# A two-norm attention and mixture-of-experts layer: earlier scales in the first normalisation, outputs written into the tile of x, low-rank inputs made seven slices ahead, and first sums copied by ScalarE

**Profile.** The page is one execution under the profiler, slowest core; times in us unless marked ns, Lnnn a source line. Parts: engine busy times, 40 slices in busy tenths (PEclk is TensorE's granted clock), DMA queues, the critical chain, the costliest instruction groups (busy, mean ns, idle before and its releaser), DMA issues.

```text
span 4625.2 us, 76924 instructions; the slowest of 8 cores (4610.2 to 4625.2 us)
## 1 busy us (share of the span) xinstructions
PE 4215.2 (91%) x25216; PEld 1645.4 (36%) x25216; DVE 2410.2 (52%) x3087; ACT 2596.1 (56%) x3032; POOL 631.3 (14%) x780
## 2 busy tenths in 40 slices
PE   4888889999998989999979888899999999899998
PEld 2322222333333434444433222223333344343443
DVE  5544443344446666767652444432334366666676
ACT  2688889888882222222226888898888711111121
POOL 2423222100000101111112222221000000000110
PEclk8999999999999999999999999999999999999999
DMA  5244632001114464545430000020011143636453
GB/s 135 49 70 69 89 45 65 15 24 42 42 60 168 140 184 148 182 151 182 142 119 8 10 6 6 6 55 1 15 37 38 59 157 129 190 129 196 134 188 122
DMA packets 106390, 417.41 MB, mean 90 GB/s; under 512 B 15840, under 2 KB 15840, under 8 KB 95968
## 3 DMA queue, kind: packets, MB, share of 16 engines
q0 software_dynamic: 62272, 287.69, 22.5%
q1 hardware_dynamic: 43744, 124.81, 8.6%
HBM read 416.48 MB, written 72.88 MB: 106 GB/s over the span
## 4 chain that ended last, share of the span: by engine, by line
PE 71%; DVE 8%; issue 8%; ACT 7%; DMA 4%; POOL 1%; DVEq 0%; ACTq 0%; SPq 0%; POOLq 0%
PE ps L819 17%; PE ps L699 10%; PE ps L726 8%; PE ps L850 8%; PE ps L731 7%; PE ps L645 5%; ACT r L959 4%; PE ps L713 3%; PE ps L757 2%; PE ps L825 2%; DVE r L1189 2%; PE ps L834 2%; DVE r L1187 2%; PE ps L865 2%; ACT r L922 2%
## 5 line engine op out<-in xcount | busy, mean ns | idle before, releaser
L959 ACT ACTIVATE r<-ps 128x1024 bf16<-128x1024 f32 x2048 | 1971.2, 1026 | 308.8 <-PE ps L713 143.7
L819 PE MATMUL ps<-r 128*128 128x512 bf16 x4096 | 938.6, 383 | 55.3 <-DVE r L1312 44.3
L731 PE MATMUL ps<-r 128*64 128x512 bf16 x4096 | 793.5, 380 | 56.3 <-DVE r L1189 56.3
L726 PE MATMUL ps<-r,ones 128*64 128x512 bf16 x4096 | 814.7, 391 | 24.4 <-DVE r L1187 20.7
L699 PE MATMUL ps<-r 64*128 64x512 bf16 x4096 | 750.8, 383 | 89.7 <-ACT r L959 77.5
L993 ACT ACTIVATE r<-ps 128x512 f32<-128x512 f32 x256 | 152.8, 597 | 830.8 <-PE ps L825 827.4
L819 PEld LDWEIGHTS ps<-r 128*128 128x128 bf16 x4096 | 401.6, 99 | 545.0 <-issue 77.9
L850 PE MATMUL ps<-r 128*128 128x512 bf16 x2048 | 486.8, 381 | 1.6 <-DVE r L1277 1.6
L576 POOL DMA_DIRECT2D r<-wfb x256 | 135.2, 528 | 2570.4 <-PE ps L834 1536.8
L997 ACT ACTIVATE r<-ps 128x512 f32<-128x512 f32 x256 | 152.9, 597 | 546.5 <-PE ps L865 525.9
L699 PEld LDWEIGHTS ps<-r 64*128 64x128 bf16 x4096 | 195.5, 93 | 739.2 <-issue 738.7
(11 more groups left out here) (127 smaller groups left out, 3657.4 us busy)
## 6 DMA issues: line engine op xcount, KB each, us to landing
r<-wfb POOLq DMA_DIRECT2D x256, 608.0 KB, 4.6
r<-w2b POOLq DMA_DIRECT2D x64, 1024.0 KB, 7.2
r<-x SPq DMA_DIRECT2D x96, 512.0 KB, 5.7
wfb<-wf POOLq DMA_DIRECT2D x32, 608.0 KB, 5.6
ssp<-r SPq DMA_DIRECT2D x32, 512.0 KB, 2.9
r<-ssp SPq DMA_DIRECT2D x32, 512.0 KB, 6.7
out<-r SPq DMA_DIRECT2D x32, 512.0 KB, 3.9
w2b<-w POOLq DMA_DIRECT2D x8, 1024.0 KB, 14.3
```

The costliest lines, as they stand in the source:

```text
L726: e.matmul(acc[1][64 * h:64 * h + 64, :], ones64, att[t % 4][:, 512 * h:512 * (h + 1)], start=(c == 0), stop=(c == NT - 1))
L731: mm = e.matmul(acc[0][64 * h:64 * h + 64, :], vb[:, D * c + 128 * p + 64 * h:D * c + 128 * p + 64 * h + 64], att[t % 4][:, 512 * h:512 * ...
L819: e.matmul(pair(r)[:, 512 * br:512 * (br + 1)], w[:, D * br + 128 * c:D * br + 128 * (c + 1)], nx[n][:, :, c, :], start=(c == 0), stop=False)
L959: e.activation(att[t % 4], pair(r), AF.Exp).then_inc(pair_free[r % 3], 2)
```

**Old kernel.**

| what | value |
|---|---|
| time, median of 3 runs | 4638.71 us (4632.9 to 5027.94) |
| the profiled execution's own time | 4626.99 us |
| span of its slowest core | 4625.2 us (cores 4610.2 to 4625.2) |
| granted TensorE clock, mean by core | 0.983 to 0.986 |
| PE (TensorE) busy | 4215.2 us, 91% |
| ACT (ScalarE) busy | 2596.1 us, 56% |
| DVE (VectorE) busy | 2410.2 us, 52% |
| POOL (GpSimd) busy | 631.3 us, 14% |
| DMA | mean 90 GB/s |
| chain that ended last | PE 71%, DVE 8%, issue 8%, ACT 7%, DMA 4% |

**Task.**

```python
xn = layernorm(x)                               # first normalisation
# attention half, on xn
h = layernorm(xn) * ln_w + ln_b                 # 16 heads of 64
q, k, v = h @ Wq + bq, h @ Wk + bk, h @ Wv + bv
q, k = l2norm(q), l2norm(k)
state = q
for _ in range(2):
    state = softmax(state @ k.T) @ v
s = xn + state @ Wo + bo
# experts half, on xn: F = 4096, E = 8 experts of rank R = 16, top 2
nx = xn * rsqrt(mean(xn * xn) + 1e-6) * norm_w
weights = normalised top-2 of softmax(nx @ gate_w.T)
h1 = nx @ w1.T + 2 * (nx @ a1[e]) @ b1[e]       # per chosen expert e
h3 = nx @ w3.T + 2 * (nx @ a3[e]) @ b3[e]
act = silu(h1) * h3
out_e = act @ w2.T + 2 * (act @ a2[e]) @ b2[e]
g = silu(sum over e of weights[e] * out_e)
out = x + s * g
```

**Patch.**

- First normalisation (batch 0): ScalarE runs `scales` two tiles ahead and `experts_in` one tile ahead of the eviction, where it ran them one tile ahead and in the same step.
- Output: the last addition writes into the tile of `x` (`xf`, now three buffers), and the store leaves from there. A first sum no longer waits for a store of `outacc`, but for the last addition of that tile; a load of `x` waits for the store three tiles earlier.
- The first sums of each chunk are copied out of PSUM by ScalarE between its two Silu instructions, and no longer by VectorE.
- The low-rank inputs of chunks 1 to 3 are made by TensorE at the end of slice 25 of the chunk before, and selected by VectorE at the start of slice 26, into doubled buffers; they were made and selected in slice 0 of their own chunk.
- The three parts of the normalisation of batch 1 stand at slices 6, 7 and 1 of 8, where they stood at 0, 2 and 3.

```diff
-    xf = [r1(24576 + 4096 * n, D, F32) for n in range(2)]
+    xf = [r1(24576, D, F32), r1(28672, D, F32), r3(27648, D, F32)]
...
-                    e.dma_start(out=out_h[b, 128 * (i - 2):128 * (i - 1), :], in_=outacc[(i - 2) % 4]
-                                ).then_inc(out_st[(i - 2) % 4], 16)
+                    e.dma_start(out=out_h[b, 128 * (i - 2):128 * (i - 1), :], in_=xf[(i - 2) % 3]
+                                ).then_inc(out_st[(i - 2) % 3], 16)
                 e.dma_start(out=sf[i % 2], in_=ssp[b, i]).then_inc(sf_ld[i % 2], 16)
-                e.dma_start(out=xf[i % 2], in_=x_h[b, 128 * i:128 * (i + 1), :]).then_inc(xf_ld[i % 2], 16)
+                if i >= 3:
+                    tile_out(e, b, i - 3)
+                e.dma_start(out=xf[i % 3], in_=x_h[b, 128 * i:128 * (i + 1), :]).then_inc(xf_ld[i % 3], 16)
...
+            def low_rank_in(tc):        # the 16 matmuls that stood in slice 0
...
-                    if f == 0:
...
+                    if fl == 0:
+                        low_rank_in(0)
...
+                    if f == NF - 7 and tc + 1 < NQ:
+                        low_rank_in(tc + 1)
...
                 scales(0, 0)
+                scales(0, 1)
+                experts_in(0, 0)
                 for i in range(NT):
                     if i + 1 < NT:
-                        scales(0, i + 1)
-                    experts_in(0, i)
+                        experts_in(0, i + 1)
+                    if i + 2 < NT:
+                        scales(0, i + 2)
                     if i >= 2:
                         values_out(0, i - 2)
                     evict(0, i)
...
+                wl = fl - LAG
+                if 0 <= wl < NFQ and wl // KG % 8 == 0:
+
+                    ro = rot["O", b, wl]
+                    e.wait_ge(o_mm, NFQ * b + wl + 1)
+                    if wl >= NF:
+                        e.wait_ge(z_f, NT * b + 4 * (wl // NF - 1) + wl % KG + 1)
+                    e.activation(outacc[wl % KG], pair(ro), AF.Copy).then_inc(pair_free[ro % 3], 2)
...
-                    if fl % 8 == 1:
-                        experts_in(b + 1, fl // 8)
+                    if fl == 1:
+                        experts_in(b + 1, 0)
+                    if fl % 8 == 7 and fl // 8 + 1 < NT:
+                        experts_in(b + 1, fl // 8 + 1)
...
+            def select(tc):             # the five VectorE operations that stood in slice 0
...
+                    if fl == 0:
+                        select(0)
+                    if f == NF - 6 and tc + 1 < NQ:
+                        select(tc + 1)
...
-                    e.tensor_tensor(o, o, xf[i % 2], ALU.add).then_inc(z_f, 1)
+                    e.wait_ge(xf_ld[i % 3], 16 * (dx_before[i % 3] * b + i // 3 + 1))
+                    e.tensor_tensor(xf[i % 3], o, xf[i % 3], ALU.add).then_inc(z_f, 1)
...
-                    if g % 8 == 0:
-                        if g >= 8:
-                            e.wait_ge(out_st[tt], 16 * (NQ * b + g // 8))
-                        e.tensor_copy(outacc[tt], pair(ro)).then_inc(pair_free[ro % 3], 2)
...
-                    if b + 1 < NB and fl % 8 in (0, 2, 3):
-                        next_norm(b + 1, fl // 8, (0, None, 1, 2)[fl % 8])
+                    if b + 1 < NB:
+
+                        i = fl // 8
+                        if fl in (0, 1, 3):
+                            next_norm(b + 1, 0, (fl + 1) // 2)
+                        if fl % 8 >= 6 and i + 1 < NT:
+                            next_norm(b + 1, i + 1, fl % 8 - 6)
+                        if fl % 8 == 1 and i >= 1:
+                            next_norm(b + 1, i, 2)
```

More of the change, by code:

```diff
@@ L110, in rotation_order @@
             if fl < NQ * NF:
-                if fl % NF == 0:
-                    use("R", b, fl // NF)
+                if fl == 0:
+                    use("R", b, 0)
                 use("H", b, fl)
@@ L115, in rotation_order @@
                 use("O", b, fl - LAG)
+            if fl < NQ * NF - NF and fl % NF == NF - 7:
+                use("R", b, fl // NF + 1)
             if b + 1 < NB and fl < NQ * NF:
@@ L251, in build_program @@
     act = [[r4(16384 + 2048 * j + 1024 * n, 512, BF16) for n in range(2)] for j in range(2)]
-    trs = [r4(20480 + 1024 * br, 512, BF16) for br in range(2)]
-    trd = [r4(22528 + 1024 * br, 512, BF16) for br in range(2)]
+    trs = [[r4(20480 + 1024 * br, 512, BF16) for br in range(2)], [r4(32768 + 1024 * br, 512, BF16) for br in range(2)]]
+    trd = [[r4(22528 + 1024 * br, 512, BF16) for br in range(2)], [r4(39936, 512, BF16), r3(31744, 512, BF16)]]
     mex = [[r4(24576 + 4096 * n + 2048 * j, 512, F32) for j in range(2)] for n in range(2)]
-    mexd = r4(32768, 512, F32)
     rt = [r4(34816 + 2048 * j, 512, F32) for j in range(2)]
+    mexd = rt[0]
     rrs = r4(38912, 512, BF16)
@@ L359, in build_program @@
     sf_ld = [sem("sf_ld0"), sem("sf_ld1")]
-    xf_ld = [sem("xf_ld0"), sem("xf_ld1")]
-    out_st = [sem(f"out_st{n}") for n in range(4)]
+    xf_ld = [sem(f"xf_ld{n}") for n in range(3)]
+    out_st = [sem(f"out_st{n}") for n in range(3)]
     NX = 2 * NU * NT
@@ L366, in build_program, with tile_out @@
     dx_before = [6, 5, 5]
+    def tile_out(e, b, i):
+        e.wait_ge(out_st[i % 3], 16 * (dx_before[i % 3] * b + i // 3 + 1))
     def tile_stored(e, b, i):
@@ L448, in sp_program @@
             for i in range(NT):
-                n = NT * b + i
                 tc = i // 4
                 if i >= 2:
-                    e.wait_ge(z_f, n - 1)
-                    e.dma_start(out=out_h[b, 128 * (i - 2):128 * (i - 1), :], in_=outacc[(i - 2) % 4]
-                                ).then_inc(out_st[(i - 2) % 4], 16)
+                    e.wait_ge(z_f, NT * b + i - 1)
+                    e.dma_start(out=out_h[b, 128 * (i - 2):128 * (i - 1), :], in_=xf[(i - 2) % 3]
+                                ).then_inc(out_st[(i - 2) % 3], 16)
                 e.dma_start(out=sf[i % 2], in_=ssp[b, i]).then_inc(sf_ld[i % 2], 16)
-                e.dma_start(out=xf[i % 2], in_=x_h[b, 128 * i:128 * (i + 1), :]).then_inc(xf_ld[i % 2], 16)
+                if i >= 3:
+                    tile_out(e, b, i - 3)
+                e.dma_start(out=xf[i % 3], in_=x_h[b, 128 * i:128 * (i + 1), :]).then_inc(xf_ld[i % 3], 16)
                 if i % 4 == 3 and tc < 2:
@@ L463, in sp_program @@
                 e.wait_ge(z_f, NT * b + i + 1)
-                e.dma_start(out=out_h[b, 128 * i:128 * (i + 1), :], in_=outacc[i % 4]).then_inc(out_st[i % 4], 16)
-        for n in range(4):
-            e.wait_ge(out_st[n], 16 * 4 * NB)
+                e.dma_start(out=out_h[b, 128 * i:128 * (i + 1), :], in_=xf[i % 3]).then_inc(out_st[i % 3], 16)
+        for n in range(3):
+            e.wait_ge(out_st[n], 16 * dx_before[n] * NB)
     def pool_program(e):
@@ L489, in scaled @@
                 if b >= 1 and j == 1:
-                    for n in range(4):
-                        e.wait_ge(out_st[n], 16 * 4 * b)
+                    for i in range(NT - 3, NT):
+                        tile_out(e, b - 1, i)
                     e.wait_ge(z_f, NT * b)
@@ L795, in pe_program @@
                 out_project(d, 1)
+            def low_rank_in(tc):
+                r = rot["R", b, tc]
+                e.wait_ge(nx_ld[tc % 2], 16 * (2 * b + tc // 2 + 1))
+                take(e, r)
+                for br, at in enumerate((a1t, a3t)):
+                    for c in range(ND):
+                        mm = e.matmul(pair(r)[:, 512 * br:512 * (br + 1)], at[:, 128 * c:128 * (c + 1)],
+                                      nx[tc % 2][:, :, c, :], start=(c == 0), stop=(c == ND - 1))
+                    mm.then_inc(r_mm, 1)
             for fl in range(NFQ + LAG):
@@ L825, in pe_program @@
                         e.matmul(pair(r)[:, 512 * br:512 * (br + 1)], w[:, 2048 + 128 * br:2048 + 128 * (br + 1)],
-                                 trs[br], start=False, stop=True).then_inc(h_mm, 1)
+                                 trs[n][br], start=False, stop=True).then_inc(h_mm, 1)
                 if 1 <= fl <= NFQ:
@@ L865, in pe_program @@
                         e.matmul(pair(r)[:, 512 * br:512 * (br + 1)], w[:, 2048 + 128 * br:2048 + 128 * (br + 1)],
-                                 trd[br], start=False, stop=True, skip_group_check=True).then_inc(h_dl, 1)
+                                 trd[n][br], start=False, stop=True, skip_group_check=True).then_inc(h_dl, 1)
+                    if f == NF - 7 and tc + 1 < NQ:
+                        low_rank_in(tc + 1)
                     if b + 1 < NB:
@@ L993, in act_program @@
                     e.activation(silu[0], pair(r)[:, 0:512], AF.Silu).then_inc(h_s0, 1)
+                wl = fl - LAG
[5 more added lines that the diff above has]
+                    e.activation(outacc[wl % KG], pair(ro), AF.Copy).then_inc(pair_free[ro % 3], 2)
+                if fl < NFQ:
                     e.wait_ge(h_dl, 2 * fg + 1)
@@ L997, in act_program @@
```

(41 more changed lines are left out.)

**After the run.** Run time went down by 0.67%.

The change made the kernel faster by 0.7%: the ratio of the times is 0.9933 (95% interval 0.9904 to 0.9962). That is about 31 us of 4635; the prediction had put the gain at 62 us and the time at 4577 us.

The account below looks back on a forecast made before the run. TensorE, busy 91% of the span, was taken as the bound, so only its idle time could be won back. 27 + 4 + 21 + 15 = 67 us, less 5 for new waits, gave 62 us: 4577 us, range 4552 to 4606.

Parts of the forecast that it names:

- The experts of batch 1: Experts of batch 1: no first sum waits for a store, about 27 us back, plus 4 us of slow clock.
- The experts of batch 0: Experts of batch 0: less VectorE lateness, 15 of 44 us PSUM-pair waits and 6 of 8 for activations, together 21 us.
- The first normalisation: First normalisation: with the experts' input a tile earlier, VectorE and TensorE set the pace instead of GpSimd, 15 us.
- New waits: 5 us taken off the gain for ScalarE's copy ahead of the second Silu and loads of x behind stores.
- The strongest way to the other side: Transpose and logits slices, first sums: PSUM pairs held longer, 2 us in each of 32, giving 4650 us, not faster.

**Why the prediction was wrong.**

The direction was right, the size was not: 62 us forecast, 31 us measured. The main cause is in the experts of the second sequence (batch 1): the waits for stores that the change removes came from loads that SyncE issues at the end of a chunk, four slow loads of routing rows above all, and with these left in place TensorE waits 18.2 us for weights there, where it had waited 28.0 us for activations. Moving the loads takes another 33 us off the changed kernel. What each step forecast, and what the stages show on the slowest cores:

**The experts of batch 1: 31 us forecast, 8.8 measured. This step failed.** It read the 15.7 us that VectorE waited for a store, and the 28.0 us that TensorE then waited for activations, as the price of the rule that a first sum of a chunk is copied only when the store from its tile has ended. It counted 27 us of these waits as won, and 4 us of slow clock behind them. The rule was only where the lateness showed. The cause was the four loads of routing rows (256 KB each, a median of 22.8 us to landing) that SyncE issues at the end of a chunk, among the output tiles' stores and loads: behind them the DMA engines are 0.85 to 0.98 busy at 139 to 176 GB/s for some 15 us. With the rule gone the weight slices were late instead, by 9.3 and 9.0 us, with the clock at 0.50, its 1.2 GHz level, in the first of these stalls. Runs settle it:

- With the output part of the change alone in the old kernel, the 28.0 us of waits became 4.0 us for activations and 16.5 us for weights, and the stage gained 6.2 us.
- SyncE also loads the next tokens (1 MB) there. With the token and routing loads moved ten and fifteen slices into the next chunk, the changed kernel had no such wait on its slowest core and took 4569.55 and 4574.07 us, 33 us less.
- With the tokens alone moved, most of the waits stayed (18.1 us against 18.2 on the slowest core; over the experts of both batches and all cores 24.5 us against 26.8). With the routing rows alone moved, the four cores that were read had none and took 4553.2 to 4563.7 us, no more than with both moved.
- With both loads moved and nothing of the change, the old kernel took 4591.08 us in one run: the move alone is worth 43 us, more than the whole change, and first sums still waited for stores. In the old kernel tokens and routing rows were not moved apart.
- With both loads moved in both kernels, this stage took 872.5 to 874.4 us on four cores of the old kernel and 870.5 to 873.4 on the eight of the changed one. Where no store is late, the whole change is worth some 1 to 2 us here.

The Trainium skill, "DMA: Bandwidth & Descriptors", "Issuing engines are not separate DMA queues", says that transfers started by different engines end up on the same 16 DMA engines. The traces agree: the late weight load (issued at 3956.3 us, used at 3980.1) is on GpSimd's queue, and it is late only while the routing loads, which are on SyncE's, stand ahead of it.

**The experts of batch 0: 21 us forecast, 12.0 measured.** The forecast was that VectorE is late with PSUM pairs and activations where its work piles up. Right in kind. Of the 44.3 us that TensorE waited for a PSUM pair released by VectorE, 15 were to go; 9.4 went (to 34.9), and 5.0 us of waits for ScalarE's second Silu, which now stands behind its copy of the first sums, came new: net 4.4. Waits for activations fell by 4.7 us (7.6 to 2.9, forecast 6) and those for weights by 1.5 (11.0 to 9.5). How much of this the low-rank inputs, the copies and the moved normalisation each gave was not separated. The routing loads cost this stage too: with the loads moved it is 16.0 us shorter still.

**The first normalisation: 15 us forecast, 6.4 measured.** The forecast was that with the experts' input made a tile earlier TensorE no longer waits for GpSimd. The 32.1 us that TensorE waited for GpSimd fell to 5.0, as forecast. But ScalarE now made the experts' input of tile i + 1, which waits for VectorE, before it evicted the values of tile i - 2. VectorE stood behind a projection of TensorE, and that projection needed the PSUM pair of those values: 25.1 us of new waits of TensorE, and 50.6 us of ScalarE for VectorE. With only the eviction put ahead, the 25.1 us became 1.8 and the attention began at 174.3 us instead of 185.2, so 17.3 us ahead of the old kernel; the 15 us were there, and the order gave 10.9 of the 17.3 away. The forecast had no term for that ring.

**New waits: 5 us forecast.** The 5.0 us for the second Silu are of that size. The 16.7 us more for weight slices over the whole run (11.0 to 27.7) were not in the sum; the forecast named loads of x behind stores as a danger, not the weights.

**The strongest way to the other side**, PSUM pairs held 2 us longer by ScalarE's copy at each of 32 slices, did not come: TensorE waited four times for it, 1.4 us the longest. The attention, which the forecast left alone, changed by +0.4 and +1.7 us.

**What to carry to other kernels.**

When an engine waits for a store, ask first why the store is late. If other transfers make it late, taking the wait away hands the lateness to the next transfer on the same DMA engines; look at the stretch for a high busy share with few GB/s, and at the DMA table for transfers that land slowly for their size, and move those.

When an instruction is pulled ahead in one engine's order, look at what it overtakes. Here the instruction that was pulled ahead waited for VectorE, VectorE waited for TensorE, and TensorE waited for the eviction that had been overtaken. Such a ring of engines turns one wait into another: here TensorE waited 27.1 us less for GpSimd and 24.5 us more for ScalarE's eviction of the values.

**What the hardware showed that was not expected.**

- The routing loads read rows of 2 KB from DRAM again for many partitions. They took a median of 22.8 us for 256 KB, 16.8 us in the run that issues them in the next chunk, where 512 KB stores took 4.4 and 5.1 us. The DMA engines were 0.97 busy at 159 GB/s in a stretch with them, and 0.99 busy at 352 GB/s with the tokens and output tiles but without them.
- Why they are slow stays open: no run changed their shape. The Trainium skill, "DMA: Bandwidth & Descriptors", "Rules for kernel authors", says that a transfer whose outermost dimension is under 16 is confined to at most that many engines; two of the four loads have 8 there. No run here shows how many engines carried them.
- A stall of 9.26 us brought the granted clock from 1.00 to 0.50 (1.2 GHz), and it was still 0.62 over the 5 us after it.
